# A selective scan on one core: another order of work inside a step, a ring of eight products

### Which function is being tuned?

```python
def step(h, inp):
    d_t, x_t, b_t, c_t = inp
    h = jnp.exp(d_t[..., None] * A) * h + (d_t * x_t)[..., None] * b_t[:, None, :]
    y_t = jnp.einsum('bdn,bn->bd', h, c_t)
    return (h, y_t)
...
proj = seq @ W_proj.T + b_proj          # u, delta, B, C
A = -jnp.exp(A_log)
delta = jax.nn.softplus(delta + dt_bias)
y = _selective_scan(x_in, delta, A, Bm, Cm, D)   # returns y + x_in * D
out = y @ W_out.T + b_out
```

### Which lines change?

The ring hc has eight buffers instead of four, and u two instead of four. The ten groups that TensorE issues through Pb move from states 1, 2, 3, 5, 6, 7, 9, 11, 13, 15 to 0, 1, 2, 4, 7, 8, 9, 11, 12, 14. ScalarE keeps a group one state after its issue, where it kept it one state ahead in its own order. VectorE finishes y at state 4 instead of 3, after the drive of state 4, and takes each residual one state after the issue of its group. At state 4 TensorE spreads B ahead of its other work. GpSimd's and ScalarE's other duties shift by one or two states, the normalisation from state 0 to state 13 of the step before.

```diff
--- before.py
+++ after.py
@@ -1193,7 +1193,7 @@
 BROWS = 2 * NST
 PARTS3 = 4 * BROWS
 BACKLOG = 4
-RING = 4
+RING = 8
 CN = 2
 CRING = 4
 CGROUPS = NST // CN
@@ -1233,7 +1233,7 @@
         gn = sb("gn", [128, ND, 2])
         xc = sb("x", [128, 4, ND, TS])
         xn = sb("xn", [128, ND, TS])
-        u = sb("u", [128, 4, ND, TS])
+        u = sb("u", [128, 2, ND, TS])
         e = sb("e", [128, ND, TS])
         delta = sb("delta", [128, 2, ND, TS])
         du = sb("du", [128, 2, ND, TS])
@@ -1291,7 +1291,7 @@
         BGROUP, UGROUP = ND, ND + 1
         PREP = 2 * ND + 1
         TURN = STEPS * (PREP + ND)
-        ISSUE = (1, 2, 3, 5, 6, 7, 9, 11, 13, 15)
+        ISSUE = (0, 1, 2, 4, 7, 8, 9, 11, 12, 14)
 
         def pooled(n):
 
@@ -1398,7 +1398,7 @@
                         met()
                         load_gn((i + 1) % PAIRS)
                     for q in range(CGROUPS):
-                        if q == 3:
+                        if q == 4:
                             store_bc(i, j + 1)
                         load_bc(i, j + (q + 2) // CGROUPS, (q + 2) % CGROUPS)
                     store(i, j - 1)
@@ -1471,6 +1471,7 @@
                 last.then_inc(y_done, 1)
 
             pe.wait_ge(consts, 16 * 9)
+            pe.sem_inc(y_done, RING - BACKLOG)
             pe.wait_ge(ready, 7)
             for k in range(ND):
                 mm(Yb[k][:, 0:TS], ident[:], hc[:, 0, k, :], start=True, stop=False)
@@ -1481,6 +1482,8 @@
             with pe.Fori(0, PAIRS) as i:
                 for j in range(STEPS):
                     for n in range(NST):
+                        if n == BACKLOG:
+                            spread(i, j, n + 1)
                         if n in ISSUE:
                             group = ISSUE.index(n)
                             for ci in range(ND):
@@ -1489,7 +1492,7 @@
                                 else:
                                     project_out(i, j - 1, group - PREP, ci)
                         add_state(i, *divmod(j * NST + n - BACKLOG, NST))
-                        if not pooled(n):
+                        if not pooled(n) and n != BACKLOG:
                             spread(i, *divmod(j * NST + n + 1 + pooled(n + 1), NST))
             for n in range(NST - BACKLOG, NST):
                 add_state(PAIRS, -1, n)
@@ -1524,7 +1527,7 @@
                     a_(bval[:], Pb[0:PARTS3, 0:TS], ACT.Identity, bias=b_bc[:, 0:1]).then_inc(p_kept, 1)
                 else:
                     k = n - UGROUP
-                    a_(u[:, j % 4, k, :], Pb[:, 0:TS], ACT.Identity, bias=vec[:, k, 0:1]).then_inc(p_kept, 1)
+                    a_(u[:, j % 2, k, :], Pb[:, 0:TS], ACT.Identity, bias=vec[:, k, 0:1]).then_inc(p_kept, 1)
 
             def softplus(i, j):
 
@@ -1567,6 +1570,7 @@
                 keep(0, 0, n)
             softplus(0, 0)
             middle_part(0, 0)
+            normalise(0, 1)
             for n in range(ODD - 1):
                 decays(0, 0, n)
             with act.Fori(0, PAIRS) as i:
@@ -1574,21 +1578,19 @@
                     for n in range(NST):
                         if n > 0 or j > 0:
                             keep_state(i, *divmod(j * NST + n - 1, NST))
+                        if n - 1 in ISSUE[:PREP]:
+                            keep(i, j + 1, ISSUE.index(n - 1))
                         if not pooled(n + 3):
                             decays(i, *divmod(j * NST + n + 3, NST))
-                        if n == 0:
-                            normalise(i, j + 1)
                         if n == 4:
                             softplus(i, j + 1)
-                        if n == 8:
+                        if n == 9:
                             middle_part(i, j + 1)
+                        if n == 13:
+                            normalise(i, j + 2)
                         if pooled(n + 1):
-                            decay_psum(i, j, n + 1, 0)
-                        if n + 1 in ISSUE[:PREP]:
-                            keep(i, j + 1, ISSUE.index(n + 1))
-                        if pooled(n + 1):
-                            decay_psum(i, j, n + 1, 1)
-                            decay_psum(i, j, n + 1, 2)
+                            for k in range(ND):
+                                decay_psum(i, j, n + 1, k)
 
         @block.gpsimd
         def _(pool):
@@ -1601,7 +1603,7 @@
             def times_u(i, j):
                 pool.wait_ge(delta_du, at(i, j, 2, 1))
                 pool.wait_ge(p_kept, at(i, j, PREP, PREP))
-                nc.gpsimd.tensor_tensor(du[:, j % 2], delta[:, j % 2], u[:, j % 4], ALU.mult).then_inc(delta_du, 1)
+                nc.gpsimd.tensor_tensor(du[:, j % 2], delta[:, j % 2], u[:, j % 2], ALU.mult).then_inc(delta_du, 1)
 
             def rest_b(i, j):
 
@@ -1612,7 +1614,7 @@
 
                 pool.wait_ge(split, at(i, j, 3, 2))
                 if not isinstance(i, int):
-                    pool.wait_ge(hc_done, at(i, j - 1, NST, RING + 10))
+                    pool.wait_ge(hc_done, at(i, j - 1, NST, RING + 11))
                 nc.gpsimd.tensor_tensor(bcs[LOW, j % 2, :], rest[LOW], bcs[LOW, j % 2, :], ALU.subtract).then_inc(split, 1)
                 pool.wait_ge(split, at(i, j, 3, 3))
 
@@ -1643,13 +1645,13 @@
                         nc.gpsimd.tensor_tensor(hc[:, n % RING], h[:, n % 4], crep[:, q % CRING, n % CN, :].unsqueeze(1).to_broadcast([128, ND, TS]), ALU.mult).then_inc(hc_done, 1)
                         if n % ODD == 0:
                             drive(i, j, n + ODD - 1)
-                        if n == 5:
+                        if n == 7:
                             rest_b(i, j + 1)
                         if n == 6:
                             add_softplus(i, j + 1)
-                        if n == 9:
+                        if n == 10:
                             low(i, j + 1)
-                        if n == 10:
+                        if n == 11:
                             times_u(i, j + 1)
 
         @block.vector
@@ -1665,7 +1667,7 @@
                 v.tensor_tensor(Db[:, :, 0:TS], du[:, j % 2], Bb[:, 0:TS].unsqueeze(1).to_broadcast([128, ND, TS]), ALU.mult).then_inc(dub_done, 1)
 
             def scan(i, j, n):
-                dve.wait_ge(hc_done, at(i, j, NST, n + 1))
+                dve.wait_ge(hc_done, at(i, j, NST, n + 1 + RING - 4))
                 if j * NST + n >= 4:
                     dve.wait_ge(state_kept, i * (STEPS * NST - 1) + (j * NST + n - 3))
                 if pooled(n):
@@ -1685,7 +1687,7 @@
 
                 dve.wait_ge(y_done, at(i, j + 1, NST, RING))
                 for k in range(ND):
-                    v.scalar_tensor_tensor(ys[:, k, :], u[:, j % 4, k, :], vec[:, k, 3:4], Yb[k][:, 0:TS], ALU.mult, ALU.add).then_inc(ys_done, 1)
+                    v.scalar_tensor_tensor(ys[:, k, :], u[:, j % 2, k, :], vec[:, k, 3:4], Yb[k][:, 0:TS], ALU.mult, ALU.add).then_inc(ys_done, 1)
 
             def residual(i, j, k):
                 dve.wait_ge(p_done, q_out(i, j, k) + 1)
@@ -1710,7 +1712,7 @@
             dve.wait_ge(soft, 1)
             v.tensor_scalar(aneg[:], aneg[:], -1.0, None, ALU.mult).then_inc(ready, 1)
             v.tensor_tensor(b_dt[:], vec[:, :, 1], vec[:, :, 2], ALU.add).then_inc(ready, 1)
-            v.memset(u[:, 3], 0.0).then_inc(ready, 1)
+            v.memset(u[:, 1], 0.0).then_inc(ready, 1)
             v.memset(xc[:, 3], 0.0).then_inc(ready, 1)
             v.memset(o6[:], 1.0).then_inc(ready, 1)
             v.memset(omx[:], 0.0).then_inc(ready, 1)
@@ -1723,10 +1725,10 @@
                     for n in range(NST):
                         if not pooled(n):
                             drive(i, j, n)
-                        if n == BACKLOG - 1:
+                        if n == BACKLOG:
                             finish_y(i, j - 1)
-                        if n in ISSUE[PREP:]:
-                            residual(i, j - 1, ISSUE.index(n) - PREP)
+                        if n - 1 in ISSUE[PREP:]:
+                            residual(i, j - 1, ISSUE.index(n - 1) - PREP)
                         scan(i, j, n)
                     statistics(i, j - 1)
                     if j == 0:
```

### What did one profiled run look like?

The page is one execution under the profiler, slowest core; times in us unless marked ns, Lnnn a source line. Parts: engine busy times, 40 slices in busy tenths (PEclk is TensorE's granted clock), DMA queues, the critical chain, the costliest instruction groups (busy, mean ns, idle before and its releaser), DMA issues. The chain is left out here.

```text
span 9992.6 us, 127174 instructions
## 1 busy us (share of the span) xinstructions
PE 8306.1 (83%) x37557; PEld 5054.1 (51%) x37557; DVE 7459.1 (75%) x8825; ACT 4684.6 (47%) x9720; POOL 5005.5 (50%) x1965
## 2 busy tenths in 40 slices
PE   7999999996666664888888888888888888889999
PEld 4666666665554552444444444444444444456666
DVE  3555555555999997999999999998999999933333
ACT  1222222224555553555555555555555555534444
POOL 0000000003766664788788787887878878800000
PEclk9999999998888886999999999999989999989999
DMA  5656666563232322222222222222222222234444
GB/s 138 156 143 151 151 146 156 142 151 71 63 82 68 77 77 72 69 72 77 70 70 77 69 73 74 72 76 68 73 76 71 71 75 71 71 108 124 125 119 116
DMA packets 333310, 952.60 MB, mean 95 GB/s; under 512 B 69200, under 2 KB 201200, under 8 KB 310896
## 3 DMA queue, kind: packets, MB, share of 16 engines
q1 hardware_dynamic: 310576, 789.77, 30.9%
q0 software_dynamic: 11264, 77.21, 3.3%
q10 hardware_dynamic: 10752, 77.10, 2.3%
HBM read 778.67 MB, written 165.21 MB: 94 GB/s over the span
## 5 line engine op out<-in xcount | busy, mean ns | idle before, releaser
L1643 POOL TENSOR_TENSOR l_hc<-l_h,l_crep 128x1176 f32<-128x1176 f32 x1024 | 2737.7, 2681 | 896.9 <-DVE l_h L1682 443.3
L433 PE MATMUL l_psum_conv<-l_hi,l_toep 112*128 112x432 f16 (+8 forms) x9600 | 2587.3, 332 | 10.5 <-issue 8.2
L1470 PE MATMUL l_psum_y<-l_hc,l_ident 128*128 128x392 f32 x6168 | 2232.5, 504 | 121.6 <-DVE l_y L1688 119.3
L1682 DVE TENSOR_TENSOR_SCAN l_h<-l_decay,l_state,l_psum_dub 128x392 f32<-128x392 f32 x2016 | 1930.1, 1013 | 22.0
L1470 PEld LDWEIGHTS l_psum_y<-l_hc,l_ident 128*128 128x128 f32 x6168 | 1207.9, 198 | 1040.8 <-issue 274.5
L433 PE MATMUL l_psum_conv<-l_lo,l_toep 112*128 112x416 f16 (+5 forms) x4800 | 1591.6, 332 | 0.0
L912 POOL TENSOR_TENSOR l_acc<-l_acc,l_prod 96x1568 f32<-96x1568 f32 x224 | 1014.3, 4530 | 535.7 <-ACT l_prod L1028 520.2
L1555 ACT ACTIVATE l_decay<-l_delta,l_aneg 128x392 f32<-128x392 f32 x2313 | 1261.4, 610 | 3.2 <-POOL l_delta L1599 2.5
L433 PEld LDWEIGHTS l_psum_conv<-l_hi,l_toep 112*128 112x128 f16 x9600 | 947.6, 99 | 612.8 <-issue 17.4
L1665 DVE TENSOR_TENSOR l_psum_dub<-l_du,l_psum_b 128x1176 f32<-128x1176 f32 x768 | 1064.5, 1386 | 75.8 <-POOL l_du L1604 36.8
L389 POOL DMA_DIRECT2D l_x<-in_x x32 | 16.5, 516 | 1984.4 <-DVEq L648 1929.8
(11 more groups left out here) (227 smaller groups left out, 12468.1 us busy)
## 6 DMA issues: line engine op xcount, KB each, us to landing
l_toep<-taps_l SPq DMA_DIRECT2D x384, 645.8 KB
l_crep<-bc_seq SPq DMA_DIRECT2D x1028, 196.0 KB, 3.4
l_toep<-taps_l SPq DMA_DIRECT2D x384, 173.2 KB
l_brep<-bc_seq SPq DMA_DIRECT2D x514, 98.0 KB, 3.2
l_x<-x SPq DMA_DIRECT2D x132, 294.0 KB, 4.7
x<-l_xo SPq DMA_DIRECT2D x130, 294.0 KB, 3.5
l_x<-in_x POOLq DMA_DIRECT2D x32, 1176.0 KB, 8.4
x<-l_out ACTq DMA_DIRECT2D x32, 1176.0 KB, 8.7
```

The lines of the kernel that those rows point to most:

```text
L433: last = mm(CV[j][:, i0 * B:(i0 + n) * B], rows_[:, r * PITCH:r * PITCH + OUT], img[:, p, i0 + d:i0 + d + n, c * B:(c + 1) * B], start=(d ...
L1470: last = mm(Yb[k][:, 0:TS], ident[:], hc[:, n % RING, k, :], start=(n == 0), stop=(n == NST - 1))
L1643: nc.gpsimd.tensor_tensor(hc[:, n % RING], h[:, n % 4], crep[:, q % CRING, n % CN, :].unsqueeze(1).to_broadcast([128, ND, TS]), ALU.mult). ...
L1682: v.tensor_tensor_scan(h[:, n % 4, k, :], decay[:, nth(n) % 4, k, :], Db[:, k, 0:TS], start, ALU.mult, ALU.add).then_inc(h_done, 1)
```

### What were the times without the change?

| what | value |
|---|---|
| median of three runs | 9983.24 us |
| profiled execution / its span | 9994.31 / 9992.6 us |
| one step of the scan (finish_y to finish_y, 6014.29 to 6089.31 us) | 75.02 us |
| VectorE, TensorE, GpSimd busy in 5200 to 5600 us | 368.61, 325.46, 324.26 of 400 us |
| granted TensorE clock there | 0.93 |
| drive on VectorE (L1665) | 1386 ns each, 12 a step |
| one scan (L1682), three a state | 1013 ns |
| ScalarE copying the state out (L1544) | 203 ns |
| ScalarE keep of delta: Abs, Relu (L1517, L1518) | 587 and 580 ns |
| ScalarE keep of u (L1527) | 586 ns |
| VectorE waits for a spread matmul (L1665 for L1463), 4100 to 8700 us | 13.8 us in 40 waits |

### Did it help?

Slower: a run takes 2.6% more time than it did.

The changed kernel takes 10238.76 us (median of four runs, 10236.44 to 10241.05) against 9983.67 us for the kernel before, a ratio of 1.0258 with a 95% interval of 1.024 to 1.0275: slower by 255 us. The prediction was 10095 us with a range up to 10200, so the direction held and the size did not.

What follows compares the result with a forecast made beforehand. VectorE was taken to bound the scan: 7.7 us of new waits against 5.45 removed add 2.3 us a step, 147 us over 64 steps, giving 10130 us, lowered to 10095, with a range of 9850 to 10200 us.

Steps and rivals of the forecast that it cites:

- the handovers: Scan, states 1, 8 and 12: chains through the shared bank make VectorE wait 1.4, 0.8 and 1.4 us, 3.6 a step.
- the last sum of y: Scan: VectorE's wait for TensorE to end y, 217.3 us in 62 steps, is removed by the change.
- the output projections: Scan: VectorE's wait for these groups of TensorE, 107.3 us in 62 steps, is removed by the change.
- three new waits: Scan: VectorE waits for spreads held behind groups of states 1, 8 and 12; 3.6 us a step at full clock, 7.7 slowed.
- a longer ring: Scan: GpSimd, busy for 81% of the stretch, gains nothing from eight buffers, as it waits for scans.
- the price of the clock: Scan: after idling 2.3 to 3.7 us, each of TensorE's three late groups runs slower, lengthening each wait by 1.38 us.
- The sum itself: Scan, 64 steps: new waits of 7.7 us against 5.45 removed, 2.3 us a step, 147 us in all, giving 10130 us.
- the clock may hold for one group: Scan: one of TensorE's three late groups may keep full clock, the reason for forecasting 10095 instead of 10130 us.
- The counter-case: Scan: TensorE keeps full clock in the new gaps, 3.6 against 5.45 us, 9865 us; faster by over 0.2% had chance 0.30.

### Why the kernel became slower, and why the prediction was right in direction and wrong in size

**The main cause.** All ten groups of projections go through one PSUM bank, and in three places of each step the change put the emptying of that bank where it makes VectorE wait: at states 1 and 8 ScalarE empties it only after copying out the state of the scan just done, at state 12 TensorE waits for the residual that VectorE computes just ahead of its scans. The spread that the next drive needs stands behind that group and an add_state in TensorE's order. VectorE, which bounds this stage (busy for 369 of 400 us in the kernel before), so waited 3.98, 2.64 and 3.48 us for the drives of states 2, 9 and 13 in a step of 78.5 us. With the keep ahead of the state copy and the first output projection one state earlier, and all the rest of the change in place, VectorE's waits for TensorE came to 30.6 us in 4300 us, where the changed kernel has 614.4 us in 4800, and the kernel took 9641.35 us: 3.4% less than the kernel before instead of 2.6% more.

**More than half of the waits is the clock.** TensorE idles 2.1 to 3.8 us ahead of these three groups. The group behind the longest idle time ran wholly at the lower clock level, 1.2 GHz (granted clock 0.50), the other two mostly (0.54 and 0.67). With small matmuls in those gaps and nothing else changed, the waits were 1.47, 0.95 and 1.78 us and the time 9878.81 us, 1.0% below the kernel before. So with the clock kept up the same order of work is a gain: the handovers took 4.2 us a step, the clock added 5.9.

**What the prediction had right.** It said that VectorE's waits for the last sum of y (3.5 us a step) and for the output projections would vanish: neither is left in the profile after. It said that three new waits come at states 2, 9 and 13, by the chains through the shared bank: those three are the ones in the trace. It put the handovers at full clock at 1.4, 0.8 and 1.4 us, 3.6 in all; with the gaps filled they measured 1.47, 0.95 and 1.78, 4.2 in all, which over 64 steps is 38 us more than said. It said that a longer ring gives GpSimd nothing, since it waits for scans: GpSimd's idle time ahead of the products is still put down to VectorE's scans, 1042.1 of 1106.4 us. That is read from the trace; no kernel with a ring of four and the rest of the change was run.

**The step that failed: the price of the clock.** The prediction took 1.38 us a group for the lower clock, from one group of the kernel before that took 3.52 instead of 2.14 us after 2.01 us of idling. That group had not been wholly in the lower level, as its granted clock of 0.59 shows (windows view of the kernel before, last columns granted clock, DMA share, GB/s):

```profile
6044.90:6048.10 3.20, 3.20 (x7) 1.70 (x7) 2.63 (x3) 1.80 (x5) 3.12 (x3) 0.59 0.00 0
```

In the changed kernel the groups took 4.29 and 3.94 us at states 1 and 8, and 3.26 at state 12, and the slow stretch reached into the add_state (the matmuls that add a product into y) behind them: 2.65 and 2.85 instead of 2.14 us at states 1 and 12. The clock added 2.5, 1.7 and 1.7 us, 5.9 in all, where 4.1 was reckoned: 1.8 us a step, 113 us. The time lies 39 us above the end of the range, 10200 us, so this miss alone carried it out.

Both parts of that price stood in the trace of the kernel before (timeline of TensorE):

```profile
6048.17 4.48 PE L1470 MATMUL l_psum_y<-l_hc,l_ident 128*128 128x392 f32 x12
...
6066.30 4.11 PE L1470 MATMUL l_psum_y<-l_hc,l_ident 128*128 128x392 f32 x12
6073.95 0.51 PE L1463 MATMUL l_psum_b<-l_bcs,l_sel 128*128 128x392 bf16 x1 [3.53 <-DVE l_psum_dub L1665]
6074.25 4.15 PE L1436 MATMUL l_psum_p<-l_xn,l_wdt 128*128 128x392 f32 x6
6078.19 2.85 PE L1470 MATMUL l_psum_y<-l_hc,l_ident 128*128 128x392 f32 x6
```

The two add_states behind the group of 3.52 us were slow too (first line), 4.48 us together where two take 4.11 at full clock (second line): 1.38 + 0.37 makes 1.7 us, what the clock then added at states 8 and 12. And after 3.53 us of idling, near the 3.7 us that the prediction expected for its longest gap, the group took 4.15 and the add_state 2.85 us, 2.7 us more than the two need at full clock, near the 2.5 us of state 1.

**A second, smaller slip.** The sum itself gave 10130 us, and the forecast went 35 us under it, "since the clock may hold for one group". It held for none: over the three groups it was 0.50, 0.54 and 0.67.

**Some of the error went the other way.** With 10.1 us of new waits against 5.45 the steps should have grown by 4.6 us; they grew by 3.9. What is left of a step without its waits shrank: one of 75.02 us (6014.29 to 6089.31) had waits of 0.97, 1.20, 0.20 and 3.68 us, which leaves 68.97, and one of 78.60 us (6044.59 to 6123.19 after the change) had 2.64, 3.48 and 4.17 us, which leaves 68.31. The timelines show part of it: finish_y, which ends y, now starts 1.29 us after the start of a drive that takes 1.39, overlapping its end, where before it began only when TensorE released it. The rest of the difference was not looked into. The prediction left this term at nothing; by the two steps it is 0.66 us a step, 42 us. With it the sum closes: 10130, 38 more for the handovers, 113 more for the clock and 42 less make 10239 us.

**The counter-case** given ahead, full clock in the gaps and 9865 us, is nearly what the kernel with the filled gaps measured, 9878.81 us. Part of that nearness is luck, since the handovers were 38 us dearer and the steps some 42 us shorter than said. Without the filling matmuls the clock did not hold.

### What carries over to other kernels?

When one PSUM bank serves a row of groups, ask of each: who empties it, what stands ahead of that emptying in its engine's own order, and what stands behind the next group in TensorE's order; a duty moved by one state can put a whole scan into that path. A wait on TensorE must be priced twice, by its handovers and by the lower clock of the work after the gap, and the second price was here up to a doubling of the whole group and a part of the next. So read the granted clock of the row that is taken as a price, count the work behind it as well, and take the row whose gap is nearest. A good change (y and residuals off the path, together with the longer ring, whose share was not tried) and a bad one (the keep behind the state copy) in one diff can hide each other: here the kernel with the good one and without the two chains is 339 us under the kernel before (9980.39 less 9641.35).

### What did the hardware show beyond what was expected?

Idle time as short as 2.10 us ahead of a group was followed by 3.94 us for it (in the kernel before, 2.01 us and one spread by 3.52 us), where 2.14 is its time at full clock, while 1.19 us was followed by 2.21 us. After 2.48 us with one spread and another 3.81 us the group took the full doubling, 4.29 us. The length of the gap alone doesn't set the price: after 3.32 us of idling, at state 12, the group took 3.26 us and the add_state behind it 2.85, 6.11 together, against 3.94 and 2.14, 6.08 together, behind the 2.10 us gap.

What differs is the moment at which the clock falls. In the kernel where ScalarE empties the bank ahead of the state copy, the same gap of 3.33 us stood ahead of the group of state 12 in two steps in a row. In the first the granted clock was 0.82 over the gap and 0.50 over the group, which took 4.29 us; in the next it was 1.00 over the gap and 0.61 over the group, which took 3.59 us. So a gap slowed even a group that had begun at full clock.

Thirty-five small fp32 matmuls a step, which compute nothing that is read, took 360 us off a kernel whose TensorE was already busy for 80% of the stage (granted clock of the whole run 0.953 instead of 0.908).
